# Six more gathers before GpSimd's first part, and unit 3's rows stored ahead of unit 2's loads

## The chip, the cores and the metric

The kernel runs on one core of a Trainium2 chip. Its engines are TensorE (PE in the profile), VectorE (DVE), ScalarE (ACT), GpSimd (POOL) and SyncE (SP, which here only issues DMAs). The metric is device microseconds of one execution; lower is better. The kernel before took 781.19 us in the median of three runs (777.96 to 784.04).

## The reference, cut to what matters

A recommendation model with a batch of 1024 samples. 39 embedding rows of 16 numbers are gathered per sample, two layers of pairwise products follow, then a small dense tower.

```python
e = stack([tbl_f[ids[:, f]] for f in range(39)], axis=1)          # (1024, 39, 16)
z0 = einsum('bid,bjd->bdij', e, e).reshape(B, D, 39 * 39)
cur0 = relu(einsum('bdk,kl->bld', z0, W0))                        # L = 128
next_h, direct0 = split(cur0, 2, axis=1)                          # 64 and 64
z1 = einsum('bid,bjd->bdij', e, next_h).reshape(B, D, 39 * 64)
cur1 = relu(einsum('bdk,kl->bld', z1, W1))
z = sum(concatenate([direct0, cur1], axis=1), axis=-1)            # (1024, 192)
h = concatenate([z, dense_ctx], axis=1)
h = relu(h @ W_top1 + b_top1); h = relu(h @ W_top2 + b_top2)
y = h @ W_top3
```

All data are float32. In layer 1 part of the products is split into a rounded high part and a remainder, for which more matmuls run.

## The kernel before

The batch is cut into 32 units of 32 samples; with 16 dimensions that makes 512 columns per unit. Each unit goes through the same path.

**GpSimd** gathers the unit's rows with ten indirect DMAs of 128 rows each (`gather(k)`, L184, k = 10 u to 10 u + 9 for unit u) into one of six buffers `emb`. In its first go it issues 40 of them, four units' worth, back to back (L197). Only then it enters its loop over the units: for three of the four tiles t of a unit it computes a remainder `z_plo` (L193), and behind tiles 0 to 3 it issues 2, 3, 3 and 4 further gathers, never beyond unit u + 5.

**SP** issues its DMAs in an order written out by hand (L270 to L292), waiting at each for its semaphores:

- `store_x(u)` waits for the unit's ten gathers and writes the buffer to `x_dram` with four DMAs (L221 once, L224 three times). They move 64-byte pieces: 1952 of them, 0.125 MB.
- `load_pair(u)` waits for that store and for the release of each target, and loads `own` (L231, 0.240 MB), `near` (L235, 0.958 MB) and `hop` (L237, 0.240 MB), the layer-0 operands. `own` waits until ScalarE has moved the hop factor of the unit before; `near` waits until VectorE has made the unit before's second product (`make_z0_far`, L453). Each of the three tiles has one buffer.
- `load_feat(u)` (L245, 1.311 MB) and `load_hidden(u)` (L257, 1.049 MB) are the replicated operands of layer 1, two buffers each.
- `store_hidden(u)` (L250) writes layer 0's hidden half to `h_dram`, from where `load_hidden` reads it; `load_tower` (L261 to L268) loads the tower's weights once, in unit 1's turn.

All of these go through SP's single DMA queue, except unit 0's hidden loads and the first two hidden stores, which ScalarE issues.

At the start SP's order is: store 0, pair 0, store 1, feat 0, pair 1, store 2, pair 2, hidden 1, feat 1. After that the loop runs over u: store u + 3; feat u + 1 and hidden u + 1 (for u of 1 and more); pair u + 3; store_hidden u + 2.

**VectorE** makes the products. Its order in unit u is: `make_z0_near(u + 2)` (L447, needs `near`), products and remainder of tile 0, `make_z0_far(u + 2)` (L453), products of tiles 1 to 3 with a sum in between (L461, L466, L474, L479, L483). In unit 0 the two layer-0 products of unit 2 come after tile 1. **ScalarE** moves factors to PSUM (L347) and rounds; **TensorE** runs `layer0(u + 2)` (L523, L526) and then `layer1(u)` (L543, L552, L553, L533, L559); every fourth unit's tower layers lie in between.

Of the kernel before, what the change touches and what calls it, by code (L numbers as in the profile page):

```python
# [12 lines left out]
UNITS = BATCH // S  # L13
# [3 lines left out]
FB, FG = P // S, 10  # L17
# [22 lines left out]
POOLED = [t for t in range(TJ) if POOL_LO[t]]  # L40
NPOOLED = len(POOLED)
ZR_BUFS, HI_BUFS, LO_BUFS, PLO_BUFS = 3, 3, 2, 2
FIRST_UNITS, POOL_GATHERS = 4, (2, 3, 3, 4)

DIRECT_DENSE = HALF + DENSE
M1, M2 = TOP1 // P, TOP2 // P
# [10 lines left out]
def tower(nc, table, ids, id_base, w0_ij, w0_ji, w1_split, w1_plain, dense_t, w_top1, b_top1, w_top2, b_top2,  # L57
# [8 lines left out]
    with ExitStack() as ctx:  # L66
# [99 lines left out]
        def stored(u):  # L166
            return 16 * (1 + len(WRAPS)) * (u // EB + 1)

        def pooled(u, t):
            return NPOOLED * u + POOLED.index(t)  # L170
# [6 lines left out]
        @block.gpsimd  # L177
        def _(pool):
            def gather(k):
                u, g = divmod(k, FG)  # L180
                q = u % EB
                if u >= EB and g == 0:
                    pool.wait_ge(x_stored[q], stored(u - EB))
                nc.gpsimd.indirect_dma_start(  # L184
                    emb[q][:, g, :], None, table,
                    bass.IndirectOffsetOnAxis(ids_sb[:, k:k + 1], 0)).then_inc(gathered[q], 16)

            def make_plo(u, t):
                n, k = TJ * u + t, pooled(u, t)
                pool.wait_ge(phi_made, k + 1)  # L190
                if k >= PLO_BUFS:
                    pool.wait_ge(plo_used, k - PLO_BUFS + 1)
                nc.gpsimd.tensor_tensor(z_plo[k % PLO_BUFS][:, 0:POOL_LO[t], :], zr[n % ZR_BUFS][:, 0:POOL_LO[t], :],  # L193
                                        z_hi[n % HI_BUFS][:, DVE_LO[t]:SPLIT[t], :].bitcast(f32), ALU.subtract).then_inc(plo_made, 1)

            pool.wait_ge(rows_made, 1)
            for k in range(FIRST_UNITS * FG):  # L197
                gather(k)
            k = FIRST_UNITS * FG
            for u in range(UNITS):  # L200
                for t in range(TJ):
                    if t in POOLED:
                        make_plo(u, t)
                    for _ in range(POOL_GATHERS[t]):
                        if k < min(u + EB, UNITS) * FG:
                            gather(k)
                            k += 1

        @block.sync
        def _(sp):  # L210
# [7 lines left out]
            def store_x(u):  # L218
                q = u % EB
                sp.wait_ge(gathered[q], 16 * FG * (u // EB + 1))  # L220
                sp.dma_start(bass.AP(x_dram.tensor, u * X_UNIT, [[DIM, P], [FB * U, FG], [1, DIM]]),  # L221
                             emb[q][:, :, :]).then_inc(x_stored[q], 16)
                for row, g0, g1, p0, p1 in WRAPS:
                    sp.dma_start(bass.AP(x_dram.tensor, u * X_UNIT + row * U, [[DIM, p1 - p0], [FB * U, g1 - g0], [1, DIM]]),  # L224
                                 emb[q][p0:p1, g0:g1, :]).then_inc(x_stored[q], 16)

            def load_pair(u):
                sp.wait_ge(x_stored[u % EB], stored(u))
                if u:
                    sp.wait_ge(factor_moved, FACTOR_AT["hop", u - 1, 0] + 1)  # L230
                sp.dma_start(own[:], bass.AP(x_dram.tensor, u * X_UNIT, [  # L231
                    [U, FIELDS], [0, CYC], [1, U]])).then_inc(own_in, 16)
                if u:
                    sp.wait_ge(z0_made, 2 * u)
                sp.dma_start(near[:], bass.AP(x_dram.tensor, u * X_UNIT, [  # L235
                    [U, FIELDS], [NEAR * U, CYC], [1, NEAR * U]])).then_inc(near_in, 16)
                sp.dma_start(hop[:], bass.AP(x_dram.tensor, u * X_UNIT + HOP * U, [  # L237
                    [U, FIELDS], [U, CYC], [1, U]])).then_inc(hop_in, 16)

            def load_feat(u):  # L240
                if u == 1:
                    sp.wait_ge(w1_parted, 1)
                if u >= 2:
                    sp.wait_ge(zr_made, TJ * (u - 1))
                sp.dma_start(feat_rep[u % 2][:], bass.AP(x_dram.tensor, u * X_UNIT, [  # L245
                    [0, GJ], [SI * U, GI], [1, SI * U]])).then_inc(feat_in[u % 2], 16)

            def store_hidden(u):
                sp.wait_ge(act0_done, u + 1)
                sp.dma_start(bass.AP(h_dram.tensor, u * H_UNIT, [[U, HALF], [1, U]]),  # L250
                             act0[u % 2][HALF:, :]).then_inc(h_stored[u % 2], 16)

            def load_hidden(u):
                if u >= 2:
                    sp.wait_ge(factor_moved, FACTOR_AT["hid", u - 2, TJ - 1] + 1)
                sp.wait_ge(h_stored[u % 2], 16 * (u // 2 + 1))
                sp.dma_start(hid_rep[u % 2][:], bass.AP(h_dram.tensor, u * H_UNIT, [  # L257
                    [TJ * U, GJ], [0, GI], [1, TJ * U]])).then_inc(hid_in[u % 2], 16)

            def load_tower():  # L260
                sp.dma_start(wt1_sb[0:HALF, 0, :], w_top1[0:HALF, :]).then_inc(mlp_in, 16)  # L261
                sp.dma_start(wt1_sb[:, 1, :], w_top1[HALF:HALF + P, :]).then_inc(mlp_in, 16)
                sp.dma_start(wt1_sb[HALF:DIRECT_DENSE, 0, :], w_top1[HALF + P:, :]).then_inc(mlp_in, 16)
                sp.dma_start(wt2_sb[:], w_top2.rearrange("(k p) m -> p k m", p=P)).then_inc(mlp_in, 16)
                sp.dma_start(wt3_sb[:], w_top3).then_inc(mlp_in, 16)
                sp.dma_start(bt1_sb[:], b_top1).then_inc(mlp_in, 16)
                sp.dma_start(bt2_sb[:], b_top2).then_inc(mlp_in, 16)
                sp.dma_start(top0[HALF:DIRECT_DENSE, :], dense_t).then_inc(mlp_in, 16)  # L268
# [6 lines left out]
            load_feat(0)  # L275
            load_pair(1)
            store_x(2)
            load_pair(2)
            load_hidden(1)
            load_feat(1)  # L280
            for u in range(UNITS):
                if u + 3 < UNITS:
                    store_x(u + 3)
                if 0 < u < UNITS - 1:
                    load_feat(u + 1)
                    load_hidden(u + 1)
                if u + 3 < UNITS:
                    load_pair(u + 3)
                if u + 2 < UNITS:
                    store_hidden(u + 2)  # L290
                if u == 1:
                    load_tower()  # L292
# [398 lines left out]
```

## Time and profile before

| | us |
|---|---|
| median of three runs (lowest, highest) | 781.19 (777.96, 784.04) |
| the profiled execution | 783.08 |
| its span in the trace | 781.2 |

| Engine | busy us | share of the span |
|---|---|---|
| PE | 735.7 | 94% |
| DVE | 691.8 | 89% |
| POOL | 498.0 | 64% |
| PEld | 450.5 | 58% |
| ACT | 378.9 | 48% |

The profile covers one execution; 1.9 us of its time lie outside the span. Times in the trace count from the span's start. PE is matmul time, PEld is the weight loads that overlap it. The page's slices are 19.5 us each: PE and DVE are at nine tenths in nearly all of them from the eighth on, and lower in the first seven. The DMA engines move 174 GB/s over the span.

### The profile page before, as it was taken

The page shows a single profiled execution, that of the slowest core. Times are in us where ns is not written, and L with a number is a line of the kernel's source. Part 1 is how long each engine was busy: PE and PEld are TensorE (multiplying, and loading weights), DVE is VectorE, ACT ScalarE, POOL GpSimd, SP SyncE. Part 2 cuts the span into 40 slices and gives each one's busy share as a digit, 9 for nine tenths or more (in the row PEclk, how much of TensorE's full clock was granted, in tenths as well). Part 3 has the DMA queues.
Part 4 walks back from the last instruction along what each step waited for, and adds up shares of the span by engine and source line. Part 5 has one row for each costly group of instructions (what it writes and reads, how often), then busy time and mean ns, then how long its engine had stood idle before and what let it go on. Part 6 is the DMA issues. An engine that isn't in the chain of part 4 may idle for free.

```text
span 781.2 us, 7785 instructions
## 1 busy us (share of the span) xinstructions
PE 735.7 (94%) x2510; PEld 450.5 (58%) x2510; DVE 691.8 (89%) x515; ACT 378.9 (48%) x538; POOL 498.0 (64%) x420
## 2 busy tenths in 40 slices
PE   0799699899999999999999999999999999999987
PEld 0334365456666666656666666656666666556755
DVE  1229597999999999999999999999999999999894
ACT  1014254455445556455445555455454565555453
POOL 6766378578666776777667766777667766432231
PEclk9999899999999999999999999999999999999999
DMA  4579688888878777887777777887777877875500
GB/s 123 125 184 208 149 201 210 203 197 190 206 177 190 191 183 177 205 212 195 171 171 191 190 181 179 212 206 190 163 185 181 197 184 183 210 201 122 128 0 1
DMA packets 101837, 136.19 MB, mean 174 GB/s; under 512 B 73148, under 2 KB 79727, under 8 KB 89861
## 3 DMA queue, kind: packets, MB, share of 16 engines
q1 hardware_dynamic: 91252, 131.75, 69.4%
q0 software_dynamic: 10240, 2.64, 3.5%
q10 hardware_dynamic: 304, 1.31, 0.7%
q8 instruction: 20, 0.33, 0.2%
q14 instruction: 21, 0.16, 0.1%
HBM read 127.46 MB, written 8.20 MB: 174 GB/s over the span
## 4 chain that ended last, share of the span: by engine, by line
PE 76%; DMA 7%; DVE 5%; POOL 5%; issue 4%; SPq 3%; ACT 1%; DVEq 0%; ACTq 0%
PE cur L543 18%; PE cur L552 11%; PE cur L553 11%; PE cur L523 11%; PE cur L526 9%; PE cur L559 7%; POOL emb L184 4%; PE cur L533 4%; DMA near<-x_dram 3%; DVE zr L466 2%; DMA x_dram<-emb 2%; PE mlp_ps L579 2%; SPq L224 2%; DMA emb<-table,ids_sb 1%; PE mlp_ps L587 1%
## 5 line engine op out<-in xcount | busy, mean ns | idle before, releaser
L184 POOL DMA_INDIRECT emb<-table,ids_sb x320 | 304.2, 951 | 88.3 <-issue 77.9
L193 POOL TENSOR_TENSOR z_plo<-zr,z_hi 128x1024 fp32r<-128x1024 f32 (+1 forms) x96 | 193.6, 2017 | 180.1 <-ACT z_hi L327 151.6
L322 ACT ACTIVATE z_hi<-zs 128x1024 fp32r<-128x1024 f32 (+1 forms) x128 | 145.3, 1135 | 288.0 <-DVE zs L461 288.0
L552 PE MATMUL cur<-z_hi,w_hi 128*128 128x512 f32 x448 | 228.3, 510 | 0.0
L466 DVE TENSOR_TENSOR zr<-feat_rep,factor 128x1536 f32<-128x1536 f32 (+1 forms) x128 | 206.1, 1610 | 0.0
L543 PE MATMUL cur<-zr,w_sb 128*128 128x512 f32 x384 | 186.6, 594 | 4.3 <-DVE zr L466 4.2
L461 DVE TENSOR_TENSOR zs<-feat_rep,factor 128x1024 f32<-128x1024 f32 (+1 forms) x128 | 173.2, 1353 | 8.3 <-ACT factor L347 4.7
L474 DVE TENSOR_TENSOR z_lo<-zs,z_hi 128x1024 fp32r<-128x1024 f32 (+1 forms) x128 | 172.2, 1346 | 9.0 <-PE cur L559 7.8
L553 PE MATMUL cur<-z_hi,w_lo 128*128 128x512 f32 x448 | 177.2, 396 | 0.0
L523 PE MATMUL cur<-z,w_sb 117*128 117x512 f32 x256 | 119.7, 611 | 14.3 <-DVE z L447 14.1
L552 PEld LDWEIGHTS cur<-z_hi,w_hi 128*128 128x128 f32 x448 | 84.4, 188 | 45.0 <-issue 26.0
L553 PEld LDWEIGHTS cur<-z_hi,w_lo 128*128 128x128 f32 x448 | 84.2, 188 | 44.8 <-issue 30.5
L447 DVE TENSOR_TENSOR z<-near,factor 117x2048 f32<-117x2048 f32 x32 | 72.7, 2272 | 41.1 <-DMA near<-x_dram 40.6
L543 PEld LDWEIGHTS cur<-zr,w_sb 128*128 128x128 f32 x384 | 72.2, 190 | 61.1 <-issue 46.5
L327 ACT ACTIVATE z_hi<-zr 128x1024 fp32r<-128x1024 f32 (+1 forms) x96 | 87.6, 913 | 22.7 <-DVE zr L466 18.3
L526 PE MATMUL cur<-z,w_sb 117*128 117x512 f32 x192 | 88.0, 594 | 0.6 <-DVE z L453 0.6
L559 PE MATMUL cur<-z_lo,w_hi 128*128 128x512 f32 x288 | 88.3, 397 | 0.0
L523 PEld LDWEIGHTS cur<-z,w_sb 117*128 117x128 f32 x256 | 48.1, 195 | 67.3 <-issue 63.8
L347 ACT ACTIVATE factor<-hid_rep 128x512 f32<-128x512 f32 x128 | 75.7, 591 | 3.6 <-DVE z L447 1.9
L526 PEld LDWEIGHTS cur<-z,w_sb 117*128 117x128 f32 x192 | 36.1, 190 | 47.9 <-issue 41.1
L559 PEld LDWEIGHTS cur<-z_lo,w_hi 128*128 128x128 f32 x288 | 54.1, 188 | 13.1
L453 DVE TENSOR_TENSOR z<-near,factor 117x1536 f32<-117x1536 f32 x32 | 55.9, 1747 | 3.7 <-ACT factor L347 2.8
(51 smaller groups left out, 339.7 us busy)
## 6 DMA issues: line engine op xcount, KB each, us to landing
feat_rep<-x_dram SPq DMA_DIRECT2D x32, 1280.0 KB, 8.6
hid_rep<-h_dram SPq DMA_DIRECT2D x31, 1024.0 KB
near<-x_dram SPq DMA_DIRECT2D x32, 936.0 KB
own<-x_dram SPq DMA_DIRECT2D x32, 234.0 KB
hop<-x_dram SPq DMA_DIRECT2D x32, 234.0 KB
emb<-table,ids_sb POOLq DMA_INDIRECT x320
h_dram<-act SPq DMA_DIRECT2D x30, 128.0 KB, 3.7
x_dram<-emb SPq DMA_DIRECT2D x32, 80.0 KB
```

Source lines behind the costliest of these rows:

```text
L184: nc.gpsimd.indirect_dma_start(emb[q][:, g, :], None, table, bass.IndirectOffsetOnAxis(ids_sb[:, k:k + 1], 0)).then_inc(gathered[q], 16)
L193: nc.gpsimd.tensor_tensor(z_plo[k % PLO_BUFS][:, 0:POOL_LO[t], :], zr[n % ZR_BUFS][:, 0:POOL_LO[t], :], z_hi[n % HI_BUFS][:, DVE_LO[t]:SPL ...
L322: nc.scalar.activation(z_hi[n % HI_BUFS][:, 0:DVE_LO[t], :], zs[:, 0:DVE_LO[t], :], ACT.Copy).then_inc(hi_made, 1)
L461: nc.vector.tensor_tensor(zs[:, 0:DVE_LO[t], :], feat_rep[u % 2][:, 0:DVE_LO[t], :], factor[k % 2][:].unsqueeze(1).broadcast_to([P, DVE_LO ...
L466: nc.vector.tensor_tensor(zr[n % ZR_BUFS][:, 0:REST[t], :], feat_rep[u % 2][:, DVE_LO[t]:, :], factor[k % 2][:].unsqueeze(1).broadcast_to( ...
L474: nc.vector.tensor_tensor(z_lo[n % LO_BUFS][:, 0:DVE_LO[t], :], zs[:, 0:DVE_LO[t], :], z_hi[n % HI_BUFS][:, 0:DVE_LO[t], :].bitcast(f32), ...
L523: nc.tensor.matmul(cur0[:], w0_sb[:, t, :], z0[:, t, :], start=t == 0, stop=False)
L526: last = nc.tensor.matmul(cur0[:], w0_sb[:, t, :], z0[:, t, :], start=False, stop=t == TILES0 - 1)
L543: last = nc.tensor.matmul(cur1[:], w1_sb[:, P_AT[t] + s, :], zr[n % ZR_BUFS][:, POOL_LO[t] + s, :], start=t == 0 and s == 0, stop=False)
L552: nc.tensor.matmul(cur1[:], w1_hi[:, S_AT[t] + s, :], z_hi[n % HI_BUFS][:, s, :], start=False, stop=False)
L553: last = nc.tensor.matmul(cur1[:], w1_lo[:, S_AT[t] + s, :], z_hi[n % HI_BUFS][:, s, :], start=False, stop=False)
L559: last = nc.tensor.matmul(cur1[:], w1_hi[:, S_AT[t] + s, :], z_lo[n % LO_BUFS][:, s, :], start=False, stop=t == TJ - 1 and s == DVE_LO[t] - 1)
```

## The change

Two edits. GpSimd's first go issues 46 gathers in place of 40: the four units' gathers and the first six of unit 4's. The loop behind it starts at k = 46. SP's `store_x(3)` moves from the head of the loop's first pass to a place right behind `store_x(2)`, ahead of `load_pair(2)`, `load_hidden(1)` and `load_feat(1)`. The number of instructions and the bytes moved are the same.

```diff
-FIRST_UNITS, POOL_GATHERS = 4, (2, 3, 3, 4)
+FIRST_GATHERS, POOL_GATHERS = 46, (2, 3, 3, 4)
...
             pool.wait_ge(rows_made, 1)
-            for k in range(FIRST_UNITS * FG):
+            for k in range(FIRST_GATHERS):
                 gather(k)
-            k = FIRST_UNITS * FG
+            k = FIRST_GATHERS
...
             load_pair(1)
             store_x(2)
+            store_x(3)
             load_pair(2)
             load_hidden(1)
             load_feat(1)
             for u in range(UNITS):
-                if u + 3 < UNITS:
+                if 0 < u and u + 3 < UNITS:
                     store_x(u + 3)
```

## Rows read from the trace of the kernel before

**Rows 1.** Waits, whole span: engine, line, releaser: total us, times, longest us

```profile
DVE z L447 <- DMA near<-x_dram: 40.6, 4, 15.1
```

**Rows 2.** Waits of DVE from 145 us to the end, its longest

```profile
DVE z_lo L474 <- PE cur L559: 7.8, 13, 0.9
```

**Rows 3.** Timeline of DVE: start us, us, engine, line, operation, count, idle before

```profile
67.51 2.29 DVE L447 TENSOR_TENSOR z<-near,factor 117x2048 f32<-117x2048 f32 x1 [0.54 <-issue]
...
88.88 2.29 DVE L447 TENSOR_TENSOR z<-near,factor 117x2048 f32<-117x2048 f32 x1 [7.76 <-DMA near<-x_dram]
...
110.37 2.27 DVE L447 TENSOR_TENSOR z<-near,factor 117x2048 f32<-117x2048 f32 x1
...
137.31 2.29 DVE L447 TENSOR_TENSOR z<-near,factor 117x2048 f32<-117x2048 f32 x1 [5.39 <-DMA near<-x_dram]
```

**Rows 4.** Timeline of PE around VectorE's two stalls

```profile
68.73 0.63 PE L533 MATMUL cur<-z_plo,w_hi 128*128 128x512 f32 x2
...
91.31 5.61 PE L523 MATMUL cur<-z,w_sb 117*128 117x512 f32 x8 [7.02 <-DVE z L447]
...
145.24 2.84 PE L526 MATMUL cur<-z,w_sb 117*128 117x512 f32 x6 [0.21 <-DVE z L453]
```

**Rows 5.** Timeline of POOL: gathers 19, 29 and 39, first z_plo, gathers 53 and 59

```profile
28.84 0.94 POOL L184 DMA_INDIRECT emb<-table,ids_sb  x1 [0.30 <-issue]
...
41.33 0.94 POOL L184 DMA_INDIRECT emb<-table,ids_sb  x1 [0.30 <-issue]
...
53.81 0.94 POOL L184 DMA_INDIRECT emb<-table,ids_sb  x1 [0.30 <-issue]
62.51 2.41 POOL L193 TENSOR_TENSOR z_plo<-zr,z_hi 128x1024 fp32r<-128x1024 f32 x1 [7.75 <-ACT z_hi L327]
...
99.16 0.94 POOL L184 DMA_INDIRECT emb<-table,ids_sb  x1 [0.31 <-issue]
...
110.71 0.94 POOL L184 DMA_INDIRECT emb<-table,ids_sb  x1 [0.30 <-issue]
```

**Rows 6.** Timeline of SP's DMA issues, 32 to 119 us

```profile
32.82 0.38 SPq L221 DMA_DIRECT2D x_dram<-emb  x1
...
47.60 0.38 SPq L221 DMA_DIRECT2D x_dram<-emb  x1
48.03 1.68 SPq L224 DMA_DIRECT2D x_dram<-emb  x3
57.04 0.82 SPq L231 DMA_DIRECT2D own<-x_dram  x1
...
62.71 13.64 SPq L224 DMA_DIRECT2D x_dram<-emb  x3
79.36 0.85 SPq L231 DMA_DIRECT2D own<-x_dram  x1
...
106.90 0.75 SPq L268 DMA_DIRECT2D low<-dense_t  x1
115.96 0.38 SPq L221 DMA_DIRECT2D x_dram<-emb  x1
...
118.08 0.59 SPq L245 DMA_DIRECT2D feat_rep<-x_dram  x1
```

**Rows 7.** Windows: stretch, us, busy per engine, PE clock, DMA share, GB/s

```profile
55.50:58.20 2.70, 2.70 (x8) 1.26 (x7) 0.68 (x1) 1.05 (x2) 0.00 (x0) 1.00 0.04 10
58.20:76.30 18.10, 16.32 (x48) 8.52 (x47) 16.73 (x12) 8.68 (x12) 10.83 (x8) 1.00 0.97 224
...
72.20:76.30 4.10, 4.10 (x11) 1.87 (x10) 4.00 (x4) 1.65 (x2) 2.21 (x2) 1.00 0.97 178
76.30:80.40 4.10, 4.10 (x15) 2.63 (x14) 3.70 (x3) 1.94 (x2) 3.07 (x4) 1.00 0.20 20
80.40:88.00 7.60, 3.89 (x14) 2.26 (x12) 0.72 (x2) 1.12 (x2) 3.55 (x4) 1.00 0.74 206
```

**Rows 8.** Timeline of ACT: unit 2's hop factor

```profile
67.36 0.58 ACT L347 ACTIVATE factor<-hop 117x512 f32<-117x512 f32 x1
```

## The prediction

> **What bounds the kernel now.** I read the table of waits first. VectorE waits four times for the operands `near`, 40.6 us in all [rows 1]. Then the same table from 145 us on: the longest entry left for VectorE is 7.8 us in 13 small pieces, and `near` is gone [rows 2]. So from 145 us on the engines pace themselves, and no DMA can shorten that part; all that this change can touch lies before. VectorE's timeline places the four: the first two belong to units 0 and 1 and lie before 48 us, ahead of anything that is edited. The third is 7.76 us before unit 3's first product at 88.88, the fourth 5.39 us before unit 5's at 137.31 [rows 3]. Between them a unit runs without a stall: 110.37 - 88.88 = 21.49 us. So 7.76 + 5.4 = 13.2 us is the most that the change can win.
>
> Why is unit 3 late? SP's timeline: unit 2's pair is issued from 57.04, the hidden and replicated loads behind it, and then the three L224 DMAs of store 3 need 13.64 us to be issued, 62.71 to 76.35 [rows 6]: the queue is full. The windows say the same from the other side: the DMA engines idle from 55.5 to 58.2 (share 0.04), are full from 58.2 to 76.3 (0.97, 224 GB/s), and then idle again to 80.4 (0.20) although `near` 3 is wanted [rows 7]. SP waits for its own small store to land and issues pair 3 only at 79.36 [rows 6]; `near` lands 9.52 us later, at 88.88.
>
> Why is unit 5 late? Store 5 waits for gather 59, which GpSimd issues at 110.71 [rows 5]; the store goes out at 115.96, feat 3 behind it at 118.08 [rows 6], and `near` 5, last in that row, lands 137.31 - 118.08 = 19.2 us later.
>
> **Part 1: 46 gathers.** A gather takes 0.94 + 0.31 us. The fortieth ends at 53.81 + 0.94 = 54.75; GpSimd then idles 7.75 us until its first `z_plo` at 62.51 [rows 5]. Six more take 6 x 1.25 = 7.5 us and end at 62.25, so they just fit: cost 0. The cover is 0.26 us thin, but a second one stands behind: the first `z_plo` ends at 64.92 and PE reads it at 68.73 [rows 4], 3.8 us later, enough for three more gathers. No gather after them is made more expensive; each simply comes six places sooner. Gather 59 takes the place that gather 53 has now, 99.16 [rows 5], 11.5 us earlier, and its wait is no longer what holds store 5.
>
> **Part 2: store 3 ahead.** Its condition is the landing of gather 39, which ends on GpSimd at 54.75. The trace has this interval for gather 19 (29.78 to 32.82, 3.04 us) and for gather 29 (42.27 to 47.60, 5.33 us, under full DMA load) [rows 5, 6]. The DMA engines are idle here, so I take 3.04: store 3 starts at 57.8. As upper bound 5.33 gives 60.1; as lower bound the store is out by 57.04, when pair 2 may start anyway, for nothing. Its four issues take 0.38 + 1.68 + 0.05 = 2.1 us, as for store 2 [rows 6], for the queue is empty. Pair 2 then starts at 59.9, 2.9 us late (bounds 0 and 5.2), and so do hidden 1 and feat 1, the DMAs that it is moved past.
>
> What does this delay cost? With own and `near` 2 (1.198 MB) at 224 GB/s, 5.35 us from 58.2, and 0.9 us until a landing is seen (88.88 against the last bytes at 88.0 [rows 3, 7]), `near` 2 lands at 64.5 now and at 67.4 after; VectorE takes it at 67.51 [rows 3]. ScalarE moves hop 2 at 67.36 [rows 8] and might wait some tenths. What is late beyond that moves VectorE's work in unit 0 only, which ends 7.76 us before `near` 3 arrives: hidden, as long as that stall is not closed. Cost 0, up to 2 us at the upper bound, and even there it is inside the remaining stall.
>
> The gain: store 3 lands long before own 3 is wanted. Own 3 is now released by hop 2's move (67.36 + 0.58 = 67.9) and `near` 3 by unit 2's far product, right behind the near one of 67.51 [rows 3], so at 71 to 72. Both stand in the queue while feat 1 is still flowing, and the idle stretch from 76.3 to 80.4 closes. The full stretch ends at 76.3 + 2.9 = 79.2, less what store 3 took in it: the last 4.1 us ran at 178 in place of 224 GB/s, (1 - 178/224) x 4.1 = 0.8 us [rows 7]. From 78.4 own and `near` 3 take 5.35 us, or 6.4 us with hop 3 (1.438 MB) mixed in, plus 0.9: `near` 3 lands at 84.6 to 85.7, I take 85.2. VectorE is ready at 88.88 - 7.76 = 81.1. So of 7.76 us 4.1 remain, and **3.7 us** are won. The bounds: with pair 2 on time, 6.6; with it 5.2 late, 1.4.
>
> [...] Own 3 is issued at 79.36, and own and `near` are in at 88.88, 9.5 us for 1.198 MB [rows 3, 6]. [...]
>
> **The second stall.** Everything in unit 1 comes 3.7 us sooner. SP's instruction before store 5 is the tower's last load, ending at 107.65 [rows 6], then 103.9. Gather 59 is long in. Store 5 can go out at 104, not 115.96; feat 3 follows at 106, or near 109 if the queue, holding the tower's loads, is full for 3 us. With the 19.2 us measured above for this row of loads `near` 5 lands at 125 to 128. It is wanted at 110.37 + 21.49 - 3.7 = 128.2. The stall closes, with 0 to 3 us to spare: **5.4 us** won. If it misses, by a us or two.
>
> PE needs no term of its own. After a stall its eight L523 matmuls are slow (5.61 us [rows 4]), but the L526 behind them still waits 0.21 us for VectorE [rows 4], so the dip is covered; PE's idle 7.02 us is the same stall seen downstream.
>
> **Sum.** 3.7 + 5.4 = 9.1 us. Against the profiled execution: 783.08 - 9.1 = 774.0. That execution stands 1.9 us above the median, which is 781.19; so the median after is 781.2 - 9.1 = **772.1 us**, 1.2% less.
>
> **The rivals.**
> - *Only one stall closes* (0.31). (a) `near` 3 is no earlier, since the bytes ahead of it set its time, and only the 5.4 us of unit 5 are won: 775.8. For it: 18 us of full DMA stand ahead. Against: 4.1 idle us follow them. (b) The first shrinks, but unit 5's loads, now close behind unit 4's and the tower's, still come late by 3 us: 3.7 + 2.4 = 6.1, 775.1. For it: a margin of 0 to 3 us.
> - *The loads are faster when queued* (0.10): then `near` 3 lands near 83 and 5.8 + 5.4 = 11.2 us are won: 770.0. [...] Against: 224 GB/s at a share of 0.97.
> - *Nothing moves* (0.04): the earlier issues do not become earlier landings, in unit 5 either, because the DMA engines' total work up to 137 us sets both: 781. For it: shares of 0.97. Against: the idle stretches at 55.5 and 76.3.
> - *Slower* (0.04): SP stands at store 3 for gather 39 with pair 2, hidden 1 and feat 1 behind it. Each us of it beyond 57.8 moves `near` 3 by one. At 57.8 the gain is 9.1, so it decides if gather 39 lands later than 66.9, 12 us after its issue; the longest such interval is 5.3. Landing at 75 would give 789.
>
> **How the numbers follow.** My case has 0.51: 8 to 10.5 us won. The range takes in the quick loads at its low end and the single stall with pair 2 late (about 3 us won) at its high end: 769.3 to 778.3; outside stay the last two rivals and the far ends, under 2 in 10. A measurement of this kernel tells about 1% from no change, 7.8 us: faster by over 1% is my case and the quick loads, less a little for my case's edge, 0.59; within 1%, 0.36; slower, 0.05.
>
> **What would show it.** In the changed profile store 3 stands at about 57.8 with L224 at 1.7 us in place of 13.64; own 3 is issued near 68; no idle DMA window between 76 and 80; VectorE's wait before unit 3's product is about 4 us and the wait at unit 5 is missing; the first `z_plo` still starts near 62.5; store 5 goes out near 104 to 107. The prediction is wrong if SP waits well past 58 for gather 39, if own 3 is issued in time and `near` 3 still lands at 88, or if a wait for `near` appears in unit 4 or 5.

## The result: half of the forecast, one stall gone and the other still there

Over 20 runs each, the changed kernel takes 778.28 us in the median (774.03 to 779.69) and the kernel before 782.45 (777.96 to 784.05). The ratio is 0.9937, with a 95% interval of 0.9923 to 0.9951: 0.6% faster, 4 to 5 us, where 9.1 us were forecast. It lies inside "within 1%", not in "faster by over 1%". The number is close to that of the first rival, variant (a), by which only unit 5's stall closes and 5.4 us are won.

The span fell from 781.2 to 776.1 us. VectorE's timeline of the changed kernel, its products that need `near`, units 2 to 5 (the column in brackets is the idle time before; it answers to [rows 3]):

```profile
71.01 2.29 DVE L448 TENSOR_TENSOR z<-near,factor 117x2048 f32<-117x2048 f32 x1 [4.86 <-DMA near<-x_dram]
...
88.23 2.29 DVE L448 TENSOR_TENSOR z<-near,factor 117x2048 f32<-117x2048 f32 x1 [3.36 <-DMA near<-x_dram]
...
110.40 2.27 DVE L448 TENSOR_TENSOR z<-near,factor 117x2048 f32<-117x2048 f32 x1
...
132.22 2.27 DVE L448 TENSOR_TENSOR z<-near,factor 117x2048 f32<-117x2048 f32 x1
```

Unit 5's product waits no more. Unit 3's waits 3.36 us in place of 7.76, which looks like the forecast 4.1, but it starts at 88.23, hardly earlier than the 88.88 of before. The wait is shorter because VectorE comes to it later: unit 2's product, which had no wait for `near` before, now has one of 4.86 us. In this profile the stall was split between two units, 4.86 and 3.36 us, and not shortened.

SP's timeline of the changed kernel (against [rows 6]):

```profile
57.30 0.36 SPq L221 DMA_DIRECT2D x_dram<-emb  x1
57.70 1.76 SPq L224 DMA_DIRECT2D x_dram<-emb  x3
59.56 0.86 SPq L231 DMA_DIRECT2D own<-x_dram  x1
60.47 0.81 SPq L235 DMA_DIRECT2D near<-x_dram  x1
...
73.50 0.81 SPq L231 DMA_DIRECT2D own<-x_dram  x1
75.25 0.81 SPq L235 DMA_DIRECT2D near<-x_dram  x1
...
105.82 0.42 SPq L221 DMA_DIRECT2D x_dram<-emb  x1
```

Store 3 goes out at 57.30 and its L224 DMAs need 1.76 us in place of 13.64. Pair 2 follows at 59.56. Store 5 goes out at 105.82, 10.1 us earlier than before. All of that is as forecast. What isn't: `near` 2, issued at 60.47, lands at 71.01; and own 3 is issued at 73.50, not near 68, since it waits for hop 2's move, which ScalarE can make only at 72.83 (the column in brackets names the DMA that it waited for):

```profile
72.83 0.60 ACT L348 ACTIVATE factor<-hop 117x512 f32<-117x512 f32 x1 [6.24 <-DMA hop<-x_dram]
```

A table by stage shows where the time went. z1 is the start of unit 1's `near` product on VectorE, z3 and z5 are those of units 3 and 5. The first column is z1 itself, the next two are differences, and the fourth is the span less z5. The rows are profiled executions of the two kernels and of the experiments below in which all fields are loaded.

| kernel | z1 | z1 to z3 | z3 to z5 | z5 to the end | span |
|---|---|---|---|---|---|
| before | 47.84 | 41.04 | 48.43 | 643.9 | 781.2 |
| changed | 47.01 | 41.22 | 43.99 | 643.9 | 776.1 |
| changed, second profile | 49.39 | 37.48 | 43.08 | 643.9 | 773.8 |
| gathers only | 47.33 | 40.66 | 42.97 | 643.8 | 774.8 |
| store only | 46.97 | 40.22 | 49.80 | 644.4 | 781.4 |
| store 3 behind pair 2 | 49.23 | 34.71 | 43.66 | 643.9 | 771.5 |
| the same, second profile | 48.36 | 38.00 | 42.97 | 643.9 | 773.2 |
| feat 1 early | 47.31 | 34.91 | 45.08 | 643.9 | 771.2 |
| feat 1 early, tower late | 46.81 | 35.44 | 42.98 | 643.9 | 769.1 |
| feat 1 early, store 3 first | 48.80 | 37.54 | 43.99 | 643.9 | 774.2 |
| pair loads split 32 + 7 | 50.87 | 40.18 | 45.63 | 643.9 | 780.6 |

The last stage differs by 0.6 us at most. From before to changed, z1 to z3 is 0.2 us longer and z3 to z5 is 4.4 us shorter; z1 is 0.8 us earlier, which lies ahead of both edits and is no gain of theirs (in the other rows with unsplit loads z1 scatters from 46.8 to 49.4).

### The profile page after: what moved, and what is told of

Same layout as the page of the kernel before. It is cut to its first block, busy times and chain, and to the rows that moved or that the text cites. A ratio compares the mean times of both kernels' runs of the same rounds, so it can differ in the third digit from the quotient of the medians.

```text
span 776.1 us, 7785 instructions
## 1 busy us (share of the span) xinstructions
PE 735.8 (95%) x2510; PEld 450.7 (58%) x2510; DVE 692.1 (89%) x515; ACT 378.8 (49%) x538; POOL 498.5 (64%) x420
## 4 chain that ended last, share of the span: by engine, by line
PE 82%; POOL 5%; DVE 4%; DMA 4%; issue 3%; ACT 1%; SPq 1%; DVEq 0%; ACTq 0%
PE cur L544 19%; PE cur L553 12%; PE cur L554 12%; PE cur L524 12%; PE cur L527 10%; PE cur L560 8%; POOL emb L184 5%; PE cur L534 4%; DVE zr L467 2%; DMA near<-x_dram 2%; PE mlp_ps L580 2%; DMA hop<-x_dram 1%; PE mlp_ps L588 1%; DVE zs L462 1%; DVE z_lo L475 1%
## 5 line engine op out<-in xcount | busy, mean ns | idle before, releaser
L554 PEld LDWEIGHTS cur<-z_hi,w_lo 128*128 128x128 f32 x448 | 84.2, 188 | 44.8 <-issue 30.5
L524 PEld LDWEIGHTS cur<-z,w_sb 117*128 117x128 f32 x256 | 47.4, 192 | 58.6 <-issue 57.8
```

The costliest lines, as they stand in the source:

```text
L524: nc.tensor.matmul(cur0[:], w0_sb[:, t, :], z0[:, t, :], start=t == 0, stop=False)
L554: last = nc.tensor.matmul(cur1[:], w1_lo[:, S_AT[t] + s, :], z_hi[n % HI_BUFS][:, s, :], start=False, stop=False)
```

## Experiments

### The two edits apart

Gathers only undoes SP's edit and keeps 46 gathers:

```diff
             store_x(2)
-            store_x(3)
             load_pair(2)
...
-                if 0 < u and u + 3 < UNITS:
+                if u + 3 < UNITS:
```

> 46 gathers in the first go, store 3 in its old place. Theory A (the gathers carry the whole gain; the store's move gives back what it wins): unit 5's stall of 5.4 us is gone, unit 3's stays near 7.8 us, the time is 5 us below before (ratio 0.993), equal to the full change. Theory B (both edits share the gain, store 3's move is what brings unit 3 forward and so frees the queue for unit 5): only 2 to 3 us are won and a wait for near stays at unit 5.

Measured: 777.61 us, ratio to the kernel before 0.9942 (0.9920 to 0.9964), not to be told from the full change. VectorE's timeline, units 2, 3 and 5:

```profile
68.70 2.29 DVE L447 TENSOR_TENSOR z<-near,factor 117x2048 f32<-117x2048 f32 x1 [0.53 <-issue]
...
87.99 2.29 DVE L447 TENSOR_TENSOR z<-near,factor 117x2048 f32<-117x2048 f32 x1 [5.68 <-DMA near<-x_dram]
...
130.96 2.27 DVE L447 TENSOR_TENSOR z<-near,factor 117x2048 f32<-117x2048 f32 x1
```

Theory A holds: the stall at unit 5 is gone with the gathers alone, and z3 to z5 is 42.97 us, twice 21.49. The wait at unit 3 is 5.68 us, where 7.8 were expected. The store in its old place still takes long to issue (10.67 us for its L224 DMAs), and unit 3's product starts at 87.99, close to the 88.23 of the full change.

Store only keeps SP's edit and goes back to 40 gathers:

```diff
-FIRST_GATHERS, POOL_GATHERS = 46, (2, 3, 3, 4)
+FIRST_GATHERS, POOL_GATHERS = 40, (2, 3, 3, 4)
```

> 40 gathers, store 3 ahead of pair 2. Theory A: near 2 lands near 71 us and VectorE waits 4 to 5 us for it, near 3 lands near 88, unit 5's stall of 5.4 us stays, since gather 59 is as late as before: time within 1 us of before (ratio 0.999 to 1.001). Theory B: near 3 lands 2 us or more earlier without the six gathers beside pair 2, and the time falls by 2 to 3 us. Theory C (the late landing of near 2 in the full change comes from the six extra gathers beside it): near 2 is in by 68 us here.

Measured: 780.63 us, ratio 0.9981 (0.9959 to 1.0002). Units 2, 3 and 5:

```profile
70.16 2.29 DVE L448 TENSOR_TENSOR z<-near,factor 117x2048 f32<-117x2048 f32 x1 [4.05 <-DMA near<-x_dram]
...
87.19 2.29 DVE L448 TENSOR_TENSOR z<-near,factor 117x2048 f32<-117x2048 f32 x1 [3.23 <-DMA near<-x_dram]
...
136.99 2.29 DVE L448 TENSOR_TENSOR z<-near,factor 117x2048 f32<-117x2048 f32 x1 [6.31 <-DMA near<-x_dram]
```

The profile is as theory A has it, and theory C falls: `near` 2 is late without the six extra gathers, so they are not what delays it. The stall at unit 2 came with the store's move here as in the first profile of the changed kernel. The time is less sharp: the ratio lies below the 0.999 that theory A names as its lower end, and its interval reaches from no gain to 3.2 us, so a small gain of the move alone isn't ruled out.

### Store 3 one place later

If pair 2's delay is what the store's move gives back, the store belongs behind pair 2:

```diff
             store_x(2)
-            store_x(3)
             load_pair(2)
+            store_x(3)
             load_hidden(1)
```

> The full change, with store 3 right behind pair 2 in place of right ahead of it (still ahead of hidden 1 and feat 1). If what the store's move gave back is pair 2's 2.5 us delay: own 2 is issued at 57, near 2 is in when VectorE wants it (no stall at unit 2), near 3 lands 2 to 2.5 us sooner, at 86, and the time falls 2 to 3 us below the full change, 775. If the store's 64-byte pieces in the stretch before near 3 are what costs, nothing is won: near 3 at 88.

Measured: 773.53 us, ratio 0.9899 (0.9870 to 0.9928) against the full change's 0.9937 (0.9923 to 0.9951). By the ratios 3 us more are won, as expected, but the intervals overlap by a little. Unit 2's product has no wait for `near`. In the profiled execution store 2 landed early and pair 2 went out at 52.23, so that it does not compare with the others; a second profile does.

> A second look at the order with store 3 right behind pair 2: in the first one store 2 happened to land 3.7 us after its issue and not 9.4, so pair 2 went out at 52. If pair 2 goes out at 56 to 57.5 here, near 2 should be in time (no stall at unit 2, or under 1 us) and near 3 land 2 to 2.5 us before the full change's 88.2, at about 86.

```profile
68.50 2.29 DVE L448 TENSOR_TENSOR z<-near,factor 117x2048 f32<-117x2048 f32 x1 [0.54 <-issue]
...
86.36 2.29 DVE L448 TENSOR_TENSOR z<-near,factor 117x2048 f32<-117x2048 f32 x1 [4.25 <-DMA near<-x_dram]
...
129.33 2.28 DVE L448 TENSOR_TENSOR z<-near,factor 117x2048 f32<-117x2048 f32 x1
```

With pair 2 at 57.55 the stall at unit 2 is gone and `near` 3 is in at 86.36, 1.9 us earlier than in the changed kernel's first profile, about as expected, but only 0.5 us earlier than in its second, below. The single time was 775.07 us.

### A second profile of the changed kernel

> A second look at the changed kernel itself: near 2 late by 3 to 5 us at unit 2, near 3 at 87 to 89, no wait at unit 5, if the first profile was typical.

```profile
69.18 2.29 DVE L448 TENSOR_TENSOR z<-near,factor 117x2048 f32<-117x2048 f32 x1 [0.66 <-DMA near<-x_dram]
...
86.87 2.29 DVE L448 TENSOR_TENSOR z<-near,factor 117x2048 f32<-117x2048 f32 x1 [3.93 <-DMA near<-x_dram]
```

This part missed: `near` 2 was only 0.66 us late. Own 2 went out at 61.88, and `near` 2 was in 7.3 us later, where the first profile had 71.01 - 59.56 = 11.45 us for the same two DMAs. Here z1 to z3 is 37.48 us, 3.56 less than before, nearly the forecast 3.7. So the same kernel has executions with and without the stall at unit 2; its 20 times lie in two groups too, six from 774.0 to 775.8 and fourteen from 777.6 to 779.7. That the stall makes the groups fits the two profiles (their times are 775.7 and 778.0) but two are too few to show it. The kernel before has a similar pair of groups (three runs at 778, the rest above 780), and its only profile is of the upper one.

Where the two executions part can be read from the DMAs. The windows run from own 2's issue to the landing of `near` 3, the first profile's first; the last two columns are the DMA share and GB/s:

```profile
59.56:88.21 28.65, 22.56 (x65) 12.50 (x65) 19.31 (x14) 10.91 (x15) 19.72 (x18) 0.94 0.89 196
```

```profile
61.88:86.85 24.97, 22.18 (x70) 12.60 (x68) 19.35 (x14) 11.05 (x15) 18.41 (x16) 1.00 0.91 224
```

The same bytes went at 196 GB/s in one and at 224 in the other. The trace also records each update that a DMA makes to its semaphore when part of its data is in. `near` 2 makes 13 of them, and one more 1.2 us after its issue. In the first profile they come from 66.09 to 70.98 us, 6.5 to 11.4 us after own 2's issue; in the second from 68.02 to 69.15, 6.1 to 7.3 us after it. The earliest parts take nearly the same time in both; some parts came 4 us late, and VectorE starts only behind the last (at 71.01 and 69.18). Feat 1, later in the queue, shows the same: 19.0 to 23.6 us after own 2's issue against 18.6 to 19.9. And `near` 3, last in this row, is in 5.05 us after feat 1 in one and 5.06 us in the other (83.16 and 88.21; 81.79 and 86.85). What held the late parts up is open.

### What sets a pair's load time

The forecast took bytes over all sixteen DMA engines. The pair loads have 117 rows from 39 fields. Three kernels load fewer fields from unit 1 on, with the rest of the kernel untouched. The rows that they leave out keep unit 0's data, so they compute another result; the engines do the same work. Theory R in the expectations counts the rows that each DMA engine carries, theory M the bytes over all of them.

The runs show the number of engines in two ways: by the updates that `near` 2 makes as data come in, and by the DMA share, a mean over sixteen engines, in a window in which hardly anything but pair loads is under way.

| fields | rows | updates of `near` 2 | run and window, us | DMA share | updates / 16 | rows / updates |
|---|---|---|---|---|---|---|
| 39 | 117 | 13 | changed, 83.6 to 84.2 | 0.81 | 0.81 | 9 |
| 35 | 105 | 7 | 35 fields, 321.0 to 324.5 | 0.46 | 0.44 | 15 |
| 32 | 96 | 16 | 32 fields, 79.6 to 83.3 | 0.99 | 1.00 | 6 |
| 26 | 78 | 13 | 26 fields, 80.0 to 81.0 | 0.82 | 0.81 | 6 |

So I take the updates as the number of engines. In the kernel with split loads, below, `near` 2 makes 24 updates: 16 for the 96 rows of 32 fields, 7 for the 21 rows of 7 fields and one behind the issue. In these five loads the number divides both the fields and the rows, and no larger one up to 16 does; other shapes were not run.

The kernel with 32 fields is shown, cut; the others have 26 and 35 in its place:

```diff
+                n = FIELDS if u == 0 else 32
+                m = n * CYC
-                sp.dma_start(own[:], bass.AP(x_dram.tensor, u * X_UNIT, [
-                    [U, FIELDS], [0, CYC], [1, U]])).then_inc(own_in, 16)
+                sp.dma_start(own[0:m], bass.AP(x_dram.tensor, u * X_UNIT, [
+                    [U, n], [0, CYC], [1, U]])).then_inc(own_in, 16)
...
```

> The full change, where from unit 1 on own, near and hop are loaded for 32 of the 39 fields (96 of 117 rows; the other 21 rows keep unit 0's data, so the result is wrong from layer 0 on; all engines do the same work). Theory R (a load's time goes by rows per DMA engine: 117 rows on 13 engines are 9 each, 96 on 16 are 6 each): near 3 lands about 5 us before its 88.2. Theory M (it goes by bytes over all 16 engines at 210 to 224 GB/s): 0.47 MB fewer, about 2 us before.

> As with 32 fields, but 26 of 39 (78 of 117 rows): again part of layer 0's operands is stale from unit 1 on. Theory R (rows per DMA engine): 78 rows on 13 engines are 6 each, as 96 on 16 are, so near 3 lands as long after own 2's issue as with 32 fields, 23.5 us, though 0.4 MB fewer are moved. Theory M (bytes): another 1.9 us sooner, 21.6 us.

> The full change, where from unit 1 on own, near and hop are loaded for 35 of the 39 fields (105 of 117 rows; the rest keeps unit 0's data, so part of layer 0's operands is stale). Theory R (rows per DMA engine; the number of engines divides both 35 and 105, so it is 7, 15 rows each in place of 9): although 10% fewer bytes are moved, near 3 lands 5 to 10 us later than the changed kernel's 25.0 to 28.7 us behind own 2's issue, so at 33 us or more, and later units stall too; the time is several us above before. Theory M (bytes over all engines): about 1 us sooner, the time as with all fields, 776.

Measured in us, each interval from own 2's issue:

| fields loaded | rows | bytes | updates of `near` 2 as data come in | to the first; the last of them | to unit 3's product | time |
|---|---|---|---|---|---|---|
| 39 (changed, first profile) | 117 | 100% | 13 | 6.5; 11.4 | 28.7 | 778.0 |
| 39 (changed, second profile) | 117 | 100% | 13 | 6.1; 7.3 | 25.0 | 775.7 |
| 35 | 105 | 90% | 7 | 9.7; 12.5 | 32.1 | 811.05 |
| 32 | 96 | 82% | 16 | 5.9; 6.2 | 23.5 | 773.61 |
| 26 | 78 | 67% | 13 | 6.4; 7.2 | 24.4 | 773.67 |

Ten per cent fewer bytes make the kernel 33 us slower than the changed one, in a single run. Theory M can't be right; theory R foretold the direction and nearly the size (33 us or more for the interval, 32.1 measured). The whole-span waits and the window from 200 to 600 us of the 35-field kernel:

```profile
DVE z L450 <- DMA near<-x_dram: 76.3, 31, 16.6
```

```profile
200.00:600.00 400.00, 392.16 (x1357) 241.95 (x1356) 376.38 (x282) 205.41 (x299) 273.53 (x230) 1.00 0.76 175
```

It waits for `near` 31 times, in nearly every unit, while the sixteen engines together are busy for 0.76 of the time; the changed kernel has 0.81 in the same window and no such wait. The trace doesn't show the engines one by one, but the share of 0.46 in the window of the table above, which lies between the last update of `own` (319.74) and the first with data of `near` (324.97), is close to the 0.44 of seven engines at work and nine idle. The two smaller loads agree with R between themselves: 26 fields take no less time than 32, though they move fewer bytes. But R's other half is not shown: nine rows on an engine (39 fields) took hardly longer than six (26 fields), 7.3 against 7.2 us to the last update when nothing held it up. That 32 fields win 5 us over all 39 is not shown either: against the second profile it is 1.5 us.

Of the times, those with 15 rows on 7 engines stand apart, and the two with 6 rows are alike.

Two DMAs in place of one, of 32 and 7 fields, should then change nothing, if the fullest engine decides. Theory K in the expectation says that the number of engines counts instead. The edit for `own`; `near` and `hop` are split alike:

```diff
+                for f0, f1 in ((0, 32), (32, FIELDS)):
+                    sp.dma_start(own[f0 * CYC:f1 * CYC], bass.AP(x_dram.tensor, u * X_UNIT + f0 * U, [
+                        [U, f1 - f0], [0, CYC], [1, U]])).then_inc(own_in, 16)
...
```

> The full change, with each of own, near and hop loaded by two DMAs, 32 fields (96 rows, dividing by 16) and 7 fields (21 rows). Theory R, the slowest DMA engine decides: the 7 fields go to 7 engines, 3 rows each, so some engines still carry 6 + 3 = 9 rows as with one DMA of 117, and near 3 lands at 87 to 89, no gain. Theory K, what counts is how many engines take part: near 3 lands 2 us or more sooner and 1 to 2 us are won.

Measured: 782.43 us, ratio 1.0003 (0.9987 to 1.0019). No gain over the kernel before, and about 5 us lost against the changed one. From own 2's issue (62.52) to unit 3's product (91.05) it takes 28.5 us, inside the changed kernel's 25.0 to 28.7; theory K, by which it should be shorter, is not borne out. Unit 3's product was expected at 87 to 89 and came at 91.05, since everything before it was late as well (z1 at 50.87). A wait of 2.58 us for `near` came back at unit 5. Which of this the three more DMAs per pair cause was not tested; splitting is no remedy.

### Taking bytes out of the full stretch

Between pair 2 and `near` 3 the queue must also move hidden 1 and feat 1. Feat 1 has been ready to load since unit 1's store:

```diff
             store_x(2)
-            store_x(3)
+            load_feat(1)
             load_pair(2)
+            store_x(3)
             load_hidden(1)
-            load_feat(1)
```

> The full change, with feat 1 issued right behind store 2 and store 3 put behind pair 2 (order: store 2, feat 1, pair 2, store 3, hidden 1). If the stretch from pair 2 to near 3 is bound by what the DMA queue must move in it, taking 1.3 MB out of it into the idle 54 to 57 us moves near 3 from 88.2 to about 82, the wait at unit 3 goes, and the time falls by 4 to 6 us below the full change (about 773). If near 3 is bound by its release (hop 2's move, unit 2's products) or its own duration, it lands at 85 or later, and 0 to 2 us are won. Risk: feat 1 ahead of pair 2 delays near 2 beyond 71.

Measured: 772.37 us, ratio 0.9875 (0.9838 to 0.9911). Units 3 and 5:

```profile
82.22 2.27 DVE L448 TENSOR_TENSOR z<-near,factor 117x2048 f32<-117x2048 f32 x1
...
127.30 2.29 DVE L448 TENSOR_TENSOR z<-near,factor 117x2048 f32<-117x2048 f32 x1 [2.06 <-DMA near<-x_dram]
```

Unit 3's stall is gone: its product starts 6 us earlier than in the first profile of the changed kernel. Two things differ from that kernel, though, feat 1's place and the store's. Against the second profile of the order with store 3 behind pair 2 only feat 1 has moved:

| kernel | `near` 3 issued | its last update |
|---|---|---|
| before | 80.25 | 88.85 |
| gathers only | 80.36 | 87.97 |
| changed, first profile | 75.25 | 88.21 |
| store only | 74.33 | 87.17 |
| changed, second profile | 73.31 | 86.85 |
| store 3 behind pair 2, second profile | 72.48 | 86.33 |
| feat 1 early | 72.66 | 80.47 |

With feat 1 out of the way `near` 3, issued at nearly the same time, is in 5.9 us sooner; feat 1's 1.311 MB over 5.9 us are 222 GB/s, the rate of the full stretch in [rows 7]. In the six profiles above it, with feat 1 in its old place, an issue up to 8 us earlier moved the landing by 2.5 us at most. With the store in its old place the late issue sets the landing: feat 1 was in at 77.8 and 77.9, before `near` 3 was issued. With the store moved the issue comes early enough, and the bytes ahead of `near` 3 set when it is in. (In the profile left out above, where pair 2 went out at 52.23, it was in at 83.03.) By the times of whole executions the two orders can't be told apart: the intervals around 0.9899 and 0.9875 overlap.

A wait of 2.06 us has come back at unit 5. The tower's 1 MB, which lies between unit 4's loads and unit 5's, may be what makes it. So it was moved as well:

```diff
-                if u == 1:
+                if u == 3:
                     load_tower()
```

> The order with feat 1 early, and the tower's loads in unit 3's turn in place of unit 1's. The stall of 2.1 us that appeared at unit 5 there was put down to the tower's 1 MB (4.5 us) between unit 4's and unit 5's loads: it goes, and 2 us are won, 770. If it is the store's issue behind a full queue instead, the stall stays.

Measured: 770.99 us, ratio 0.9865 (0.9839 to 0.9891), the fastest of all. Unit 5's product starts at 125.23 with no wait, 2.07 us earlier:

```profile
125.23 2.27 DVE L448 TENSOR_TENSOR z<-near,factor 117x2048 f32<-117x2048 f32 x1
```

The wait went with the tower's loads, in one profile of each kernel; the two ratios overlap and don't show it.

The last one puts store 3 back ahead of pair 2, with feat 1 early:

> The full change with feat 1 behind store 2 and nothing else moved (store 3 still ahead of pair 2). If pair 2's delay is what costs, near 2 lands at 71 us or later, because feat 1 also delays gather 39's landing, a stall of 4 to 6 us at unit 2 stays; near 3 is still in time behind it, since the 1.3 MB are out of its way. Time 773 to 776, between the full change and the order with store 3 behind pair 2.

Measured: 778.34 us, ratio 0.9959 (0.9939 to 0.9979), worse than I expected (773 to 776); the stall at unit 2 is 3.17 us in the profile, where 4 to 6 were expected. SP and VectorE at units 2 and 3:

```profile
63.79 0.37 SPq L221 DMA_DIRECT2D x_dram<-emb  x1
64.20 1.68 SPq L224 DMA_DIRECT2D x_dram<-emb  x3
65.98 0.84 SPq L231 DMA_DIRECT2D own<-x_dram  x1
```

```profile
72.81 2.29 DVE L448 TENSOR_TENSOR z<-near,factor 117x2048 f32<-117x2048 f32 x1 [3.17 <-DMA near<-x_dram]
...
86.34 2.27 DVE L448 TENSOR_TENSOR z<-near,factor 117x2048 f32<-117x2048 f32 x1
```

With feat 1 flowing beside the gathers, SP waits for gather 39 until 63.79 (57.30 in the changed kernel) and pair 2 goes out at 65.98. That is the mechanism of the "slower" rival, at a smaller size: a store put ahead of a load makes the load wait for the store's gathers. Against the order with the store behind pair 2 (ratio 0.9875 against 0.9959) it costs over 6 us, and here the intervals lie apart.

## Why the prediction was wrong, point by point

- **Which waits matter: right.** From unit 5's product on, every kernel of the table by stage takes 643.8 to 644.4 us. What moved lies before it.
- **46 gathers cost nothing, and end unit 5's stall: right.** The first `z_plo` starts at 63.03, with no idle time left before it, and nobody waits for it. Store 5 went out at 105.82 (forecast 104 to 107). The gathers alone give all of the gain that can be told from none (0.9942, against 0.9937 for both edits).
- **Store 3 at 57.8, pair 2 at 59.9: right** (57.30 and 59.56). The idle DMA window from 76.3 to 80.4 us has closed too: share 0.84 in place of 0.20.
- **"`near` 2 lands at 67.4": missed.** Its last update came at 70.98 in the first profile of the changed kernel and at 70.13 in store only. The prediction has 7.5 us from own 2's issue; measured were 11.4, 10.6 (store only) and 7.3 us (second profile). Already in the kernel before it was 8.3 us, from 57.04 to 65.36, not 64.5 as the prediction has it. Hop 2 was moved at 72.83, and own 3 was issued at 73.50 in place of 68. That this delay costs nothing by itself held, though narrowly: VectorE was ready for `near` 3 at 88.23 - 3.36 = 84.87, before the forecast landing.
- **"The full stretch ends at 78.4, `near` 3 lands at 85.2", 3.7 us won: this step failed, and here is the missing time.** The prediction has 18.5 us from own 2's issue to the end of feat 1, at 224 GB/s. Feat 1's last update came 23.6 us after it in the first profile (196 GB/s over the stretch), 23.1 in store only and 19.9 in the second profile (224 GB/s). `near` 3 followed 5.05 us behind feat 1, where the prediction has 6.8, and its product started at 88.23 and 86.87. The late issue of own 3 is not the reason: in the second profile `near` 3 was issued 1.9 us earlier, and its distance to feat 1 was the same. The rate of 224 GB/s is met in one execution and missed in the other, where some parts of each load came 4 to 5 us behind the others; the prediction gave this scatter no term, and its cause stays open. By the times, 14 of 20 lie in the first profile's group, and there moving the store won nothing that stands clear of noise (store only: 0.9959 to 1.0002).
- **"The dip is covered": wrong by 1 us in the first profile.** From unit 3's product to unit 5's the changed kernel takes 43.99 us there, not 42.98; in the second profile it is 43.08, and 42.97 with the gathers only. PE's timeline and a window of the first profile:

```profile
90.67 3.67 PE L524 MATMUL cur<-z,w_sb 117*128 117x512 f32 x8 [1.19 <-DVE z L448]
...
96.17 4.26 PE L527 MATMUL cur<-z,w_sb 117*128 117x512 f32 x6 [1.83 <-DVE z L454]
```

```profile
97.00:101.00 4.00, 4.00 (x7) 1.55 (x6) 4.00 (x5) 3.57 (x5) 2.93 (x4) 0.57 0.94 204
```

PE idled 1.19 and 1.83 us here, and the clock granted from 97 to 101 us was 0.57 in the mean (0.50 from 98 to 100). The first eight matmuls ran fast (3.67 us) and the six behind them slowly (4.26 us; 2.84 at [rows 4]). In the kernel before it was the first eight that were slow (5.61 us, granted clock 0.50 from 91 to 95 us), and in the second profile too (6.56 us, then 2.74; 0.50 from 90 to 94 us), while VectorE's far product was awaited anyway. Behind that product nothing covers the loss: PE starts unit 1's layer 1 12.0 us after unit 3's product starts, against 10.6 us before.
- **The rivals.** Variant (a), 775.8 us at 0.31, named both the number and the reason ("the bytes ahead of it set its time"); the table of `near` 3's issues and landings bears it out. The evidence against it, 4 us of idle DMA behind the full stretch, was real, but pair 2's delay of 2.5 us and the longer flow behind it took its place.
- **The quick loads, 11.2 us at 0.10.** No run shows the time by which `near` 3 would land near 83 and 5.8 us be won; the low end of the range leaned on it too. Measured: `own` and `near` 3 of the kernel before were in 9.5 us after own 3's issue, those of unit 2 took 7.3 and 11.4 us in the two profiles of the changed kernel, and with feat 1 in its old place `near` 3 was in at 86.33 to 88.85 in the six profiles of the table. The 9.1 us of my case don't rest on it.

## What to carry to other kernels

Before a load is costed by its bytes, ask over how many DMA engines its shape spreads it: 35 fields in place of 39 moved fewer bytes, made 7 updates in place of 13 and cost 33 us. Before a load is issued earlier, ask what stands ahead of it in the queue: issuing `near` 3 up to 8 us earlier won 2.5 us at most, taking 1.3 MB from ahead of it won 5.9. When a small store is moved ahead of a load, ask what the store waits for: with feat 1 early, the store ahead of pair 2 cost over 6 us against behind it. And a stall downstream hides a delay only as long as it lasts: in that kernel `near` 3 came in time, and the 3.17 us of waiting at unit 2 had no cover left.

## What was not expected of the hardware

One and the same queue order gave 7.3 and 11.45 us for `own` and `near` of unit 2 in two executions of the same kernel. The earliest parts of the load were in after 6.1 and 6.5 us; the difference is in the last of its 13 parts. With 35 fields, `near` made 7 updates, and the kernel waited for it in nearly every unit at a DMA share of 0.76; the changed kernel had 0.81 and no such wait. The share is a mean over sixteen engines and doesn't show what binds.
